# A two-layer graph attention kernel: the second attention's probabilities are split before they are turned, turned by DMA, and every engine's order is new

**Profiler page.** One profiled execution on the slowest core, in us unless ns is written; L12 is line 12 of the kernel. 1 busy time (PEld: TensorE's weight loads), 2 busy tenths in 40 slices (PEclk: granted clock), 3 DMA queues, 4 the chain that ended last, 5 costly groups with the idle time before them and its releaser, 6 DMA issues.

```text
span 1868.9 us, 55654 instructions
## 1 busy us (share of the span) xinstructions
PE 1783.5 (95%) x22153; PEld 1300.9 (70%) x22153; DVE 1762.9 (94%) x3892; ACT 1758.8 (94%) x4244; POOL 1187.4 (64%) x1594
## 2 busy tenths in 40 slices
PE   2599999999999999999999999999999999999996
PEld 1367777777777777777777777777777777777764
DVE  6899999999999999999999999999999999999984
ACT  3799999999999999999999999999999999999982
POOL 6666666666666666666666666666666666666642
PEclk9899999999999999999999999999999999999998
DMA  4567667677677677776776766766767677667651
GB/s 129 93 118 130 133 127 140 122 130 139 125 130 137 129 131 129 133 134 129 131 133 126 135 132 128 140 124 128 137 128 132 134 131 134 124 130 139 116 116 43
DMA packets 754179, 237.38 MB, mean 127 GB/s; under 512 B 717824, under 2 KB 753152, under 8 KB 753920
## 3 DMA queue, kind: packets, MB, share of 16 engines
q1 hardware_dynamic: 753920, 233.83, 66.5%
HBM read 31.61 MB, written 25.17 MB: 30 GB/s over the span
## 4 chain that ended last, share of the span: by engine, by line
PE 79%; DMA 8%; DVE 8%; ACT 2%; POOL 2%; issue 1%; SPq 1%; POOLq 0%; DVEq 0%
PE ps L738 12%; PE ps L739 11%; PE ps L741 11%; PE ps L752 5%; DMA p0Ta<-p0n 4%; PE ps L766 4%; PE ps L772 4%; PE ps L811 3%; PE ps L817 3%; PE ps L814 3%; PE ps L730 3%; PE ps L731 3%; PE ps L732 3%; PE ps L792 3%; PE ps L789 3%; PE ps L786 3%
## 5 line engine op out<-in xcount | busy, mean ns | idle before, releaser
L367 POOL TENSOR_TENSOR eh<-fexp,hq 128x384 f32<-128x384 f32 x128 | 128.1, 1001 | 352.1 <-DVE fexp L598 352.1
L407 ACT ACTIVATE lk<-lk,mx 128x128 f32<-128x128 f32 x1024 | 313.9, 390 | 0.1
L738 PE MATMUL ps<-whi,h0T 128*128 128x384 f16 x768 | 253.1, 330 | 14.4 <-DMA h0T<-h0n 9.2
L739 PE MATMUL ps<-wlo,h0T 128*128 128x384 f16 x768 | 252.7, 329 | 0.0
L440 ACT ACTIVATE p<-ps,mx 128x128 f32<-128x128 f32 x768 | 208.8, 367 | 9.9 <-DVE mx L586 9.9
L371 POOL TENSOR_TENSOR h0n<-h,h0n 128x384 f16<-128x384 f32 x128 | 118.2, 923 | 112.1 <-ACT h0n L458 112.1
L378 POOL TENSOR_TENSOR hp<-hp 128x384 f16<-128x384 f32 x128 | 114.2, 893 | 91.8 <-ACT hp L469 91.7
L741 PE MATMUL ps<-whi,h0T 128*128 128x384 f16 x768 | 168.9, 329 | 0.0
L479 ACT ACTIVATE lk<-lk,mx 128x128 f32<-128x128 f32 x512 | 163.9, 405 | 4.2 <-DVE mx L638 4.2
L594 DVE TENSOR_TENSOR p0n<-lk,p0n 128x1024 f16<-128x1024 f32 x128 | 156.0, 1219 | 0.2 <-ACT p0n L430 0.2
L646 DVE TENSOR_REDUCE mx<-lk 128x8 f32<-128x1024 f32 x128 | 154.2, 1205 | 0.1
(11 more groups left out here) (188 smaller groups left out, 6935.6 us busy)
## 6 DMA issues: line engine op xcount, KB each, us to landing
xin<-in_x SPq DMA_DIRECT2D x128, 192.0 KB, 2.7
out_x<-res SPq DMA_DIRECT2D x128, 192.0 KB, 2.9
adj<-in_adj SPq DMA_DIRECT2D x16, 128.0 KB, 2.7
h0T<-h0n SPq DMA_TRANSPOSE x128, 2.8
rows_d<-sdT SPq DMA_DIRECT2D x128, 6.0 KB
p0Tb<-p0m SPq DMA_TRANSPOSE x128, 3.1
p0Ta<-p0n SPq DMA_TRANSPOSE x128, 4.4
h1T<-h1n SPq DMA_TRANSPOSE x128, 2.8
```

The source lines that it names most:

```text
L407: last = nc.scalar.activation(lk[:, g % 3, h, :], lk[:, g % 3, h, :], ACT.Exp, bias=mx0[:, g % 2, h:h + 1])
L738: mm(dst, xT[:, 0, c, :], whi[:, w, c, :], start=(c == 0 and bias is None), stop=False)
L739: mm(dst, xT[:, 0, c, :], wlo[:, w, c, :], start=False, stop=False)
```

**Timings so far.**

- time, median of 3 runs: 1870.3 us (1867.23 to 1872.84)
- the profiled execution: its time, its span: 1870.86 us, 1868.9 us
- granted TensorE clock, mean of the span: 0.992
- TensorE busy: 1783.5 us (95%)
- VectorE busy: 1762.9 us (94%)
- ScalarE busy: 1758.8 us (94%)
- GpSimd busy: 1187.4 us (64%)
- chain that ended last: TensorE 79%, DMA 8%, VectorE 8%, ScalarE 2%, GpSimd 2%
- SyncE's DMA queue: 753,920 packets, 233.83 MB, 66.5% of 16 engines' span
- transposes by DMA, issue to landing, median: h0T 2.8, p0Ta 4.4, p0Tb 3.1, h1T 2.8, cxT 2.8 us

**Computes.**

```python
# first layer, on h = relu(layernorm(x))
h = jnp.einsum('bnd,ade->bane', feat_in, W)
th = jnp.tanh(h)
attn_src = jnp.einsum('bane,aeo->bano', th, w_src)
attn_dst = jnp.einsum('bane,aeo->bano', th, w_dst)
attn = attn_src + jnp.swapaxes(attn_dst, 2, 3)
attn = jnp.where(attn >= 0, attn, LEAKY_ALPHA * attn)
attn = jnp.where(mask, jnp.float32(-999.0), attn)
attn = jax.nn.softmax(attn, axis=-1)
feat_out = jnp.einsum('banm,bame->bane', attn, h) + b
...
feat_out = jax.nn.elu(feat_out)
gate = jax.nn.sigmoid(feat_in @ H_w.T + H_b)
return gate * feat_out + (1.0 - gate) * feat_in
...
# second layer, on relu(layernorm(x)) of the first one's sum
scores = jnp.einsum('bhqd,bhkd->bhqk', q, k) / np.sqrt(HEAD_SIZE)
bias = jnp.where(graph_mask, 0.0, NEG)[:, None]
probs = jax.nn.softmax(scores + bias, axis=-1)
ctx = jnp.einsum('bhqk,bhkd->bhqd', probs, v)
ctx = ctx.transpose(0, 2, 1, 3).reshape(seq_inputs.shape[0], seq_inputs.shape[1], H)
return ctx @ Wf + bf
```

**Patch.** The second attention's probabilities are no longer turned on TensorE. VectorE adds the logarithm of the scale to the negated maxima, ScalarE's exponentials so give scaled probabilities, ScalarE copies them to float16 and GpSimd subtracts for the low half, both in natural layout, and one DMA transpose of 128x1536 turns them. The high half of the context moves from GpSimd to ScalarE, and the sum of the input and the normed input from GpSimd to VectorE. The bias passes read three parts in rows 96 to 98, with rows 96 to 127 as their operand, and stand ahead of their projections as instructions of their own. Most PSUM banks have other tenants, and the order of the operations within a step is a new one on every engine, with other graph offsets: TensorE now projects the first layer of graph t in step t (before, t-2) and the output of graph t-8 (before, t-9).

```diff
-        sel_b = sb("sel_b", [96, P], BF16)
-        hb3 = sb("hb3", [96, D], BF16)
-        split_rest = sb("split_rest", [96, D])
-        part = sb("part", [96, D], BF16)
-        fb3 = sb("fb3", [96, D], BF16)
+        sel_b = sb("sel_b", [P, P], BF16)
+        rows_3 = sb("rows_3", [P, 2])
+        hb3 = sb("hb3", [P, D], BF16)
+        fb3 = sb("fb3", [P, D], BF16)
...
-        p1T = sb("p1T", [P, 2, 2, HP, KC, N], F16)
+        p1n = sb("p1n", [P, 2, 2, HEADS, N], F16)
+        p1T = sb("p1T", [P, 2, 2, HEADS, N], F16)
...
-        B_G, B_HH, B_SD, B_ZZ, B_PV0, B_QK = 3, 4, 0, 5, 1, 2
-        B_V, B_S, B_P1T, B_PV1, B_O = 4, 5, 0, 0, 2
+        B_G, B_HH, B_SD, B_ZZ, B_PV0 = 4, 7, 5, 3, 3
+        B_QK, B_V, B_S, B_PV1, B_O = 1, 6, 1, 7, 0
...
@@ SyncE @@
+                if 0 <= t - 8 < NB:
+                    g = t - 8
+                    after(sp, "p1_lo", g)
+                    sp.dma_start_transpose(p1T[:, g % 2].rearrange("p q a n -> p (q a) n"),
+                                           p1n[:, g % 2].rearrange("p q a n -> p (q a n)")).then_inc(p1T_moved[g % 2], 16)
...
@@ GpSimd @@
-            nc.gpsimd.memset(sel_b[:], 0.0).then_inc(consts_set, 1)
+            nc.gpsimd.memset(sel_b[:], 1.0).then_inc(consts_set, 1)
...
+                rest, some = split_rest, part
                 step(nc.gpsimd.tensor_scalar(row, row, a, b, ALU.mult, ALU.mult))
+                step(nc.gpsimd.tensor_scalar(row, row, rows_3[:, 0:1], 1.0, ALU.mult, ALU.mult))
+                for after_row in (rows_3[:, 1:2], ident[:, 98:99]):
+                    step(nc.gpsimd.tensor_copy(some, row))
+                    step(nc.gpsimd.tensor_scalar(rest, some, after_row, 1.0, ALU.mult, ALU.mult))
+                    step(nc.gpsimd.tensor_tensor(row, row, rest, ALU.subtract))
+                nc.gpsimd.tensor_copy(parts[:], row).then_inc(bias_split, 1)
                 pool.wait_ge(bias_split, done)
 
             def body(t):
...
+                    after(pool, "p1_hi", g)
+                    nc.gpsimd.tensor_tensor(p1n[:, g % 2, 1], p1[:, g % 2].rearrange("p b c n -> p (b c) n"), p1n[:, g % 2, 0], ALU.subtract).then_inc(s["p1_lo"], 1)
...
-                    nc.gpsimd.tensor_tensor(xh[:, g % 4, :], xin[:, g % 6, :], hq[:, g % 4, :], ALU.add).then_inc(s["xh"], 1)
...
-                    after(pool, "cx", g)
-                    nc.gpsimd.tensor_copy(cxn[:, g % 2, 0], cx[:, g % 2, :]).then_inc(s["cx_hi"], 1)
...
@@ ScalarE @@
-                    after(act, "p1T_mm", g)
-                    nc.scalar.mul(p1T[:, g % 2, 0], two_banks(B_P1T, KC), PS).then_inc(s["p1_hi"], 1)
...
+                    after(act, "p1", g)
+                    nc.scalar.copy(p1n[:, g % 2, 0], p1[:, g % 2].rearrange("p b c n -> p (b c) n")).then_inc(s["p1_hi"], 1)
...
+                    after(act, "cx", g)
+                    nc.scalar.copy(cxn[:, g % 2, 0], cx[:, g % 2, :]).then_inc(s["cx_hi"], 1)
...
@@ VectorE @@
+                nc.vector.tensor_reduce(rows_3[:, 0:1], ident[:, 96:99], AX_X, ALU.add)
+                nc.vector.tensor_reduce(rows_3[:, 1:2], ident[:, 97:99], AX_X, ALU.add).then_inc(rows_set, 1)
...
-                    after(dve, "p1_hi", g)
-                    nc.vector.scalar_tensor_tensor(p1T[:, g % 2, 1], two_banks(B_P1T, KC), PS, p1T[:, g % 2, 0], ALU.mult,
-                                                   ALU.subtract).then_inc(s["p1_lo"], 1)
...
+                    after(dve, "hq", g)
+                    nc.vector.tensor_tensor(xh[:, g % 4, :], xin[:, g % 6, :], hq[:, g % 4, :], ALU.add).then_inc(s["xh"], 1)
...
+                    after(dve, "mx1", g)
+                    nc.vector.tensor_scalar(mx1[:, g % 2], mx1[:, g % 2], LN_PS, None, ALU.add).then_inc(s["mx1s"], 1)
...
@@ TensorE @@
-            def project(dst, xT, w, bias=None, stop=True):
+            def project(dst, xT, w, bias=None, start=True, stop=True):
                 if bias is not None:
                     mm(dst, sel_b[:], bias[:], start=True, stop=False)
                 for c in range(KC):
-                    mm(dst, xT[:, 0, c, :], whi[:, w, c, :], start=(c == 0 and bias is None), stop=False)
+                    mm(dst, xT[:, 0, c, :], whi[:, w, c, :], start=(c == 0 and bias is None and start), stop=False)
...
-                    after(pe, "p1", g)
-                    for h in range(HEADS):
-                        last = nc.tensor.transpose(bank(B_P1T + h % 2)[:, h // 2, :], p1[:, g % 2, h % 2, h // 2, :], ident[:])
-                    last.then_inc(s["p1T_mm"], 1)
...
-                    project(ps[:, B_G, 0:D], h0T[:, g % 2], W_G, hb3).then_inc(s["gate_mm"], 1)
...
-                    project(ps[:, B_O, 0:D], cxT[:, g % 2], W_F, fb3).then_inc(s["out_mm"], 1)
...
+                    project(ps[:, B_O, 0:D], cxT[:, g % 2], W_F, start=False).then_inc(s["out_mm"], 1)
...
+                if 0 <= t - 1 < NB:
+                    g = t - 1
+                    mm(ps[:, B_G, 0:D], sel_b[96:128, :], hb3[96:128, :], start=True, stop=False).then_inc(s["gate_bias_mm"], 1)
+                if 0 <= t - 7 < NB:
+                    g = t - 7
+                    after(pe, "res", g - 1)
+                    mm(ps[:, B_O, 0:D], sel_b[96:128, :], fb3[96:128, :], start=True, stop=False).then_inc(s["out_bias_mm"], 1)
...
+                    project(ps[:, B_G, 0:D], h0T[:, g % 2], W_G, start=False).then_inc(s["gate_mm"], 1)
...
+                    loaded(pe, p1T_moved, g, 2)
+                    after(pe, "v_lo", g)
+                    after(pe, "hp32", g + 6)
+                    for h in range(HEADS):
+                        last = values_of(ps[:, B_PV1, h * (DH + 1):(h + 1) * (DH + 1)], p1T[:, g % 2, :, h % 2 * KC + h // 2, :], vp[:, g % 3, :, h, :])
+                    last.then_inc(s["pv1_mm"], 1)
...
```

More of the change, by code:

```diff
@@ L183, in program @@
         bias_part = sem("bias_part")
+        rows_set = sem("rows_set")
         bias_split = sem("bias_split")
@@ L189, in program @@
         p0Ta_moved = [sem(f"p0Ta_moved{i}") for i in range(2)]
+        p1T_moved = [sem(f"p1T_moved{i}") for i in range(2)]
         h0T_moved = [sem(f"h0T_moved{i}") for i in range(2)]
@@ L408, in body @@
                     last.then_inc(s["p0a"], 1)
+                if 0 <= t - 8 < NB:
+                    g = t - 8
+                    after(act, "cx", g)
+                    nc.scalar.copy(cxn[:, g % 2, 0], cx[:, g % 2, :]).then_inc(s["cx_hi"], 1)
+                if 0 <= t - 2 < NB:
+                    g = t - 2
+                    after(act, "sdT_mm", g)
+                    nc.scalar.copy(sdT[:, g % 2, :], sdT_bank).then_inc(s["sdT"], 1)
+                if 0 <= t - 3 < NB:
+                    g = t - 3
+                    after(act, "p0a", g)
+                    nc.scalar.copy(p0n[:, g % 2, 0], lk[:, g % 3, 0:2 * AB, :]).then_inc(s["p0Ta_hi"], 1)
+                    after(act, "mx0sb", g)
+                    for h in range(2 * AB, A):
+                        last = nc.scalar.activation(lk[:, g % 3, h, :], lk[:, g % 3, h, :], ACT.Exp, bias=mx0[:, g % 2, h:h + 1])
+                    last.then_inc(s["p0b"], 1)
                 if 0 <= t - 5 < NB:
@@ L434, in body @@
                     nc.scalar.activation(fexp[:, g % 2, :], feat[:, g % 2, :], ACT.Exp, bias=neg1[:]).then_inc(s["fexp"], 1)
-                if 0 <= t - 6 < NB:
-                    g = t - 6
-                    after(act, "mx1", g)
-                    for h in range(HEADS):
-                        n, m = h % 2, h // 2
-                        last = nc.scalar.activation(p1[:, g % 2, n, m, :], bank(B_S + n)[:, m, :], ACT.Exp, bias=mx1[:, g % 2, n, m:m + 1])
-                    last.then_inc(s["p1"], 1)
+                if 0 <= t - 3 < NB:
+                    g = t - 3
+                    after(act, "p0b", g)
+                    nc.scalar.copy(p0m[:, g % 2, 0], lk[:, g % 3, 2 * AB:A, :]).then_inc(s["p0Tb_hi"], 1)
                 if t < NB:
@@ L661, in body @@
[L661 to L669 removed]
+                    after(dve, "qk_mm", g)
@@ new lines, in body @@
+                if 0 <= t - 1 < NB:
+                    g = t - 1
+                    after(dve, "ths", g)
+                    nc.vector.tensor_reduce(sd32[:, g % 2, :], ths[:, g % 2].rearrange("p k (a e) -> p (k a) e", e=E), AX_X,
+                                            ALU.add).then_inc(s["sd32"], 1)
+                if 0 <= t - 4 < NB:
+                    g = t - 4
+                    after(dve, "eh", g)
+                    nc.vector.scalar_tensor_tensor(eh[:, g % 2, :], gb[:, g % 4, :], 1.0, eh[:, g % 2, :], ALU.add,
+                                                   ALU.mult).then_inc(s["gated"], 1)
@@ new lines, in body @@
+                if 0 <= t - 2 < NB:
+                    g = t - 2
+                    after(dve, "mx0a", g)
+                    nc.vector.tensor_scalar(mx0[:, g % 2, 0:2 * AB], mx0[:, g % 2, 0:2 * AB], LN_PS, None, ALU.add).then_inc(s["mx0s"], 1)
+                if 0 <= t - 1 < NB:
+                    g = t - 1
```

(42 more changed lines are left out.)

492 lines of the change are left out of this document (212 added, 280 removed).

**Effect.** The edit cost 0.98% of the run time.

The changed kernel takes 1888.2 us (median; 1886.92 to 1893.98) against 1869.8 us before (four executions of each): a ratio of 1.0098, 95% interval 1.0086 to 1.0110. It is slower by 1%, about 18 us. The profiled execution spans 1886.2 us (before: 1868.9).

A forecast was written before the change was run, and what follows sets the result against it. ScalarE was to become the bound at about 14.0 us for each graph, 14.1 with 1% of waits; 128 x 0.27 is about 35 us more than before, giving 1903 us, range 1855 to 1940.

The forecast's parts named there:

- fill and drain: At the pipeline's start and end: fewer PSUM hand-overs give a little time back; no size given.
- ScalarE as the bound: Steady stretch: ScalarE rises from 13.58 to about 14.0 us for each graph, 14.1 with waits, about 35 us more.
- The copy's price: ScalarE's new copy of the context's high half, like the 503 ns copy, counted as 0.42 us for each graph.
- The forecast's own rival: ScalarE's new order packs tighter, below VectorE's 13.2 us; about 13.4 us for each graph, 1815 us; chance of faster 0.22.
- TensorE's gain: Six transposes leave TensorE, 105.0 us in all or 0.82 us for each graph: from 13.75 to about 12.9.
- the bias passes gain nothing by fewer rows: TensorE's bias passes keep their 384 columns, so no gain was counted for them.
- VectorE's relief: VectorE loses the 953 ns split, gains adds of about 555 ns and 0.17 us: from 13.42 to about 13.2 us.
- GpSimd changes little and stays off the path: GpSimd's work was claimed to change little and not to bound the graph; no size given.
- The fuller DMA queue: DMA transposes grow from 5,376 to 6,912 columns for each graph, adding some waiting in a queue already using 0.70.

**Why the prediction was right in its direction and wrong in its sum.**

The forecast was 1903 us (1855 to 1940), most likely slower; the measured time is 1888.2 us, 1% slower than 1869.8. The direction and the range hold. The sum behind them does not, and that it came within 15 us is partly luck: 35 us more were to come from the steady stretch, which gave about 4 (0.03 us for each of 128 graphs), while fill and drain, counted as a small gain, gave 13.7.

**The main cause.** Six transposes left TensorE, and the graph in the steady stretch did not get shorter: 13.86 us before, 13.89 after. Before, TensorE set that length, with 0.08 us of idle time for each graph. After, it is idle 0.44 us, and no single engine sets the length. The chain of waits, followed back from the last instruction of the changed kernel, goes 75 times from one tangent (tanh) of the first layer to a later one between graphs 20 and 110: 33 times through ScalarE's operations alone, 13.82 us for a graph, 31 times through a transpose by DMA, 13.8 to 14.3 us for a graph, and 11 times from ScalarE's leaky scores through VectorE's maxima and source sums and TensorE's projections back to the tangent, 13.77 us. Such rounds, ways from an operation back to the same operation of a later graph, stand side by side with nearly the same length, so that relieving one leaves the next. On top, filling the pipeline takes 9.3 us longer for the first ten graphs and draining it 4.4 us, and these two are most of the 17.3 us between the profiled executions.

**ScalarE as the bound: the step that failed.** The forecast said that ScalarE takes over the context's copy, rises from 13.58 to 14.0 us for each graph and holds it at 14.1, 35 us more in all. Measured are 13.79 us of ScalarE and a graph of 13.89. The copy's price was sound: the next operation starts 402 ns after it, and with the copy left out ScalarE falls by 0.36 us. Two things were missed. First, the new order gives time back: the mean time from one operation's start to the next one's, without idle time, fell for the last four heads' exponentials from 320 to 295 ns each, for the second norm's activation from 694 to 603 and for the gate's tangent from 590 to 464 ns, since the next operation no longer has to wait behind them; 0.1 us was lost again at one other place, the copy of the projection's high half, from 404 to 506 ns. The forecast's own rival had named such packing, but as far as below 13.2 us. The Trainium skill says in "ScalarE: Activation LUTs", "What ACT_TABLE_LOAD costs", that back-to-back ACTIVATEs overlap by about 93 ns; the trace before roughly agrees, with 620 ns for an activation of 128x384 and 518 ns to the next start, and the second norm's activation and the gate's tangent gained 91 and 126 ns. Second, ScalarE does not hold the graph alone. With the copy left out the graph stayed at 13.90 us and ScalarE stood idle 0.47 us; with the copy done twice ScalarE was busy 399.9 of 400 us and the graph 14.14 us. Less the copy's 0.41 us that is about 13.73 us for ScalarE alone in the changed kernel, close below the other rounds.

**TensorE's gain: mis-sized.** Counted were 0.82 us for each graph, the group's 105 us by 128. TensorE's busy time fell by 0.34 us. From start to start the transposes had taken 0.66 us, since their time overlaps that of their neighbours, and some of that came back elsewhere: the output's bias pass went from 167 to 268 ns to the next start (without idle time), the values of the first eight heads from 609 to 695 ns for each graph. That the bias passes gain nothing by fewer rows was right: 341 and 331 ns on 96 rows, 337 and 322 ns on 32.

**VectorE's relief: gone.** Forecast was a fall from 13.42 to 13.2 us by the balance of operations. It stayed (13.45 us between graphs 20 and 110 in both kernels), because operations with both inputs in SBUF, the on-chip memory of the tiles, stood longer beside GpSimd: 216 to 403 ns for a subtraction of 24 elements, 1219 to 1311 ns for one of 1,024. The Trainium skill's page "SBUF — State Buffer" says under "Who interferes with whom" that a VectorE instruction with two SBUF inputs contends with a GpSimd instruction that reads SBUF, and that it depends on the order of issue which of them waits. The traces agree: VectorE's 128x24 subtraction overlaps the same GpSimd subtraction in each of 90 steady graphs, and takes 0.21 us in the 67 in which it starts 37 to 48 ns after it, and 0.92 us in the 23 in which it starts 59 to 82 ns after it. GpSimd's 128x384 subtraction ahead of the gate took 1.00 us before and 1.72 us where it starts inside VectorE's 0.95 us product. When the context's copy was put back on GpSimd, VectorE rose by 0.32 us for each graph and the kernel to 1897.5 us. That GpSimd changes little and stays off the path was therefore only half right: it rose from 9.05 to 10.37 us, still has 3.5 us to spare for each graph, and its operations lengthen VectorE's part of the rounds.

**Fill and drain: the wrong sign.** The forecast expected a little back, because PSUM hand-overs fall away. In the fill, ScalarE copies the first two graphs' high halves behind the weights' copies and then stands idle 6.9 and 7.4 us for projections that wait for them; with those copies put ahead of the weights' the first ten graphs took 5.5 us less and the kernel 1882.3 us. In the drain, the last graph's probabilities have a longer way. Before, from the exponentials to the context (ScalarE's and VectorE's timelines):

```profile
1852.05 1.66 ACT L440 ACTIVATE p<-ps,mx 128x128 f32<-128x128 f32 x6 [6.46 <-DVE mx L586]
...
1857.58 0.56 DVE L668 TENSOR_TENSOR cx<-ps,rd 128x384 f32<-128x384 f32 x1
```

and after:

```profile
1862.59 1.66 ACT L412 ACTIVATE p<-ps,mx 128x128 f32<-128x128 f32 x6 [6.83 <-DVE mx L678]
...
1874.11 0.56 DVE L595 TENSOR_TENSOR cx<-ps,rd 128x384 f32<-128x384 f32 x1
```

That is 5.5 us from start to start by way of PSUM, and 11.5 us by way of a copy, a subtraction on GpSimd and a transpose by DMA. With that transpose left out, beside ScalarE's copy of the context, the drain was 4.5 us shorter than with the copy alone left out.

**The fuller DMA queue** was named as a source of some waiting. The added transposes are a small one: with them left out, beside the copy, the queue's share in a window of 400 us went from 0.84 back to 0.70 and the graph from 13.90 to 13.85 us. The way through the transposes that are left still matters, as 66 of the 81 ways from one tangent to a later one went through them in that kernel.

**What stays open.** That rounds of hand-overs, and no single engine, hold the graph rests on the chain, on two runs in which less work on ScalarE, and less on the DMA queue too, left its length within 0.05 us while TensorE, ScalarE and VectorE each stood idle 0.38 to 0.48 us, and on the exchange of two projections and their tangents, which moved it by 0.47 and 0.66 us with the same instructions. A third exchange, of VectorE's maxima, moved it by 3.1 us, but it also lengthened VectorE's operations beside GpSimd's by 2.8 us for each graph. All exchanges tried made the graph longer; that a shorter round makes it shorter was not shown. Nor was the 24-element subtraction kept clear of GpSimd's, which would show what its long case costs the graph. Of the fill's 9.3 us, 3.8 were not traced to an operation.

**What to carry to other kernels.**

When several engines are each 97 to 99% busy, taking work from the one that ends last may bring little, as here: the fixed orders of the others and their hand-overs were the next limit, close behind. Before an engine that is 99% busy is called the bound, leave some of its work out; if the step stays, follow the chain around many steps and count the rounds, as one that stands out in a single stretch can be one of several. A tile's longer way (copy, subtract, DMA) may be nearly free in the steady stretch and is still paid once in the drain, and a new order can cost again at the start.

**What the runs showed of the hardware.**

VectorE's subtraction of 128x24 elements overlapped a GpSimd subtraction of 128x384 in every steady graph of the changed kernel. It took 0.21 us when it started 37 to 48 ns after GpSimd's, which then took 1.00 us, and 0.92 us when it started 59 to 82 ns after it, to 64 to 75 ns past the end of GpSimd's 0.93 us: it stood for the whole of the other. Moving a 0.5 us copy onto GpSimd, which had 3.5 us to spare for each graph, raised the long cases from 23 to 51 of 90 graphs and cost VectorE 0.32 us for each graph.

A bias pass of 384 columns took 337 and 322 ns with 32 rows and 341 and 331 ns with 96.
